# Eight filler products on TensorE around the second attention of a four-layer kernel

## What was changed

VectorE fills `squared` with ones as its first instruction and counts that on `pads_ok`, so the waits for all of the pads go from 5 to 6 and `warm_up` waits for 1. `warm_up` now takes products of 128 x 128 by 128 x 512 of `squared` into all of bank X2; nothing reads them. It is called twice with 4, in front of and behind `turn_attention(1)`.

```diff
+            def filler_rows():
+                v.memset(squared[:, :], 1.0).then_inc(pads_ok, 1)
+
...
+            filler_rows()
             zeros_and_ones()
             channel_mask()
...
                 if u == 0:
-                    pe.wait_ge(pads_ok, 5)
+                    pe.wait_ge(pads_ok, 6)
...
             def warm_up(n):
 
-                pe.wait_ge(pads_ok, 5)
+                pe.wait_ge(pads_ok, 1)
                 for _ in range(n):
-                    mm(bank["X2"][:, 0:2 * P].rearrange("p (a n) -> p a n", n=P), ident_b[:, :],
-                       ident_b[:, None, :].broadcast_to((P, 2, P)), start=True, stop=True)
+                    mm(bank["X2"][:, :], squared[:, 0:P], squared[:, :], start=True, stop=True)
...
             mix_first(0, free=None)
             mix_first(1, free=(ctx_ok, 0))
+            warm_up(4)
             turn_attention(1, free=(diag0_ok, 0, 2))
+            warm_up(4)
             cond_turned(0, 0, free=(att_dve[1], 0, 3))
             repeat_attention(1, free=(att_dve[1], 0, 7))
```

## The program it belongs to

```python
def cond(x, embedding, W0, b0, W1, b1, W2, b2, weight, bias_k):      # layers 0, 2 and 3
    h = gelu(embedding @ W0 + b0)
    h = gelu(h @ W1 + b1)
    att = softmax(h @ W2 + b2)
    agg_w = einsum('bk,koi->boi', att, weight[..., 0])
    agg_b = att @ bias_k
    return einsum('boi,bih->boh', agg_w, x) + agg_b[:, :, None]

x = x + L0_ffn(cond(x, cond_128, ...), ...)        # base product and 2 of 8 low-rank experts
x = x + L1_ffn(L1_cond(x, cond_128, ...), ...)     # convolution of 9 taps, then the same form
x = x + L2_ffn(cond(x, cond_128, ...), ...)        # quantized gate, up and down
x = x + L3_ffn(cond(x, cond_128, ...), ...)        # base product and mapped experts
```

## Baseline

| | before |
|---|---|
| median of 3 runs | 160.86 us (159.46 to 161.02) |
| the profiled execution's own time | 160.69 us |
| span of its slowest core (core 6) | 158.8 us |
| spans of the 8 cores | 154.8 to 158.8 us |
| TensorE (PE) busy | 138.1 us, 87% |
| VectorE (DVE) busy | 119.9 us, 76% |
| ScalarE (ACT) busy | 103.2 us, 65% |
| GpSimd (POOL) busy | 76.0 us, 48% |
| chain that ended last | PE 52%, DVE 13%, DMA 13%, ACT 9% |

### One profiled run, no edit

How to read it: one execution, slowest core, us unless ns; L and a number is a source line. 1 busy time by engine, 2 the same in 40 slices (tenths; PEclk the granted TensorE clock), 3 DMA queues, 4 the chain that set the end, 5 groups by cost and what they waited for, 6 DMA issues and landing times.

```text
span 158.8 us, 2767 instructions; the slowest of 8 cores (154.8 to 158.8 us)
## 1 busy us (share of the span) xinstructions
PE 138.1 (87%) x793; PEld 104.4 (66%) x796; DVE 119.9 (76%) x392; ACT 103.2 (65%) x213; POOL 76.0 (48%) x85
## 2 busy tenths in 40 slices
PE   0248779999999996999999589889799999999992
PEld 0247669888988784878776356565475768568861
DVE  4028836779998849999999578999989996827571
ACT  3288805357799983976697577996584787561210
POOL 5344624564886826404072537565172554296300
PEclk9999999999999999999999959999999999999999
DMA  4999999996970058739866947890040004003003
GB/s 118 211 251 280 306 279 267 322 306 157 277 215 4 2 127 248 217 46 203 120 141 221 227 97 54 132 210 14 4 91 0 0 0 95 2 0 132 0 4 132
DMA packets 21554, 21.88 MB, mean 138 GB/s; under 512 B 11680, under 2 KB 14051, under 8 KB 21539
## 3 DMA queue, kind: packets, MB, share of 16 engines
q1 hardware_dynamic: 21539, 21.70, 54.9%
HBM read 18.11 MB, written 1.06 MB: 121 GB/s over the span
## 4 chain that ended last, share of the span: by engine, by line
PE 52%; DVE 13%; DMA 13%; ACT 9%; issue 7%; POOL 2%; SPq 2%; DVEq 0%; ACTq 0%; POOLq 0%
DMA wslot<-in_wd 6%; PE X L1674 6%; PE X L1819 4%; DMA wslot<-in_w 4%; PE YA L315 3%; PE HB L1734 3%; DMA wd<-whole 3%; PE YA L316 3%; PE YA L317 3%; PE U L1781 3%; PE G L1781 3%; PE HB L1738 2%; ACT wgu L718 2%; DVE hw L1171 2%; PE YB L315 2%
## 5 line engine op out<-in xcount | busy, mean ns | idle before, releaser
L524 POOL TENSOR_TENSOR w_both<-wslot,w_both 128x648 fp32r<-128x648 f32 (+1 forms) x12 | 18.8, 1575 | 15.2 <-ACT w_both L704 15.2
L575 POOL TENSOR_TENSOR late<-gu 128x344 f32<-128x344 f32 x16 | 14.8, 935 | 13.7 <-DVE gu L1307 7.4
L560 POOL TENSOR_TENSOR x<-x,bias 128x512 f32<-128x512 f32 x12 | 15.4, 1295 | 2.6 <-PE X L1674 2.4
L1781 PE MATMUL U<-wgu,q_t 128*128 128x344 bf16 x64 | 12.9, 328 | 1.0 <-DVE gu L1307 1.0
L1781 PE MATMUL G<-wgu,q_t 128*128 128x344 bf16 x64 | 12.6, 321 | 0.4 <-DVE gu L1298 0.4
L704 ACT ACTIVATE w_both<-wslot 128x648 fp32r<-128x648 f32 (+1 forms) x12 | 8.8, 740 | 4.6 <-DMA wslot<-in_w 4.2
L315 PE MATMUL YA<-w_both,c_hi 128*128 128x512 f32 x24 | 11.2, 466 | 0.0
L315 PE MATMUL YB<-w_both,c_hi 128*128 128x512 f32 x24 | 10.6, 440 | 0.0
L1674 PEld LDWEIGHTS X<-bd,x 128*128 128x128 f32 x64 | 10.2, 227 | 0.5
L1734 PE MATMUL HB<-w_both,c_hi 128*128 128x272 f32 (+1 forms) x48 | 9.8, 328 | 0.5 <-ACT c_hi L748 0.4
L1819 PE MATMUL X<-wd,q_t 128*128 128x512 bf16 (+1 forms) x41 | 10.0, 379 | 0.2
(11 more groups left out here) (257 smaller groups left out, 415.5 us busy)
## 6 DMA issues: line engine op xcount, KB each, us to landing
wslot<-in_w SPq DMA_DIRECT2D x8, 324.0 KB, 6.9
late<-in_wgu SPq DMA_DIRECT2D x10, 256.0 KB, 5.7
wgu_s<-scales SPq DMA_DIRECT2D x4, 344.0 KB, 9.9
wslot<-in_w SPq DMA_DIRECT2D x4, 328.0 KB, 6.2
wgu_s<-in_wgu SPq DMA_DIRECT2D x5, 256.0 KB, 11.9
x<-in_x SPq DMA_DIRECT2D x4, 256.0 KB, 7.9
wslot<-in_b SPq DMA_DIRECT2D x3, 256.0 KB, 5.0
gu<-in_wgu SPq DMA_DIRECT2D x3, 256.0 KB, 8.4
```

The source lines that it names most:

```text
L524: g.tensor_tensor(lo, wslot[n % WSLOTS][:, 0:w], hi.bitcast(fp32), ALU.subtract).then_inc(w_lo_ok, 1)
L560: g.tensor_tensor(x[:, t, :], x[:, t, :], bias[l][:, :], ALU.add).then_inc(xb_ok[l], 1)
L575: g.tensor_tensor(hh[t % 2][:, c * ICH:(c + 1) * ICH], gu[:, c % 2, 1, :], gu[:, c % 2, 0, :], ALU.mult).then_inc(h_ok, 1)
L1781: last = mm(bank[b][:, 0:ICH], q_t[t % 2][:, k, :], wgu[:, k, at:at + ICH], start=(k == 0), stop=(k == KH - 1))
```

## Forecast, written ahead of the run

TensorE was taken to bound the slowest core from 21 to 45 us, at 1.2 GHz until about 30.5 us. An earlier clock gains 2.8 us, less 0.8 leaves 2.0, of which 1.4 arrive: 160.9 - 1.4 = 159.5 us (156.8 to 162.2, 8 of 10).

## Timing with the edit

Faster: a run takes 1.5% less time than it did.

| | before | with the eight fillers |
|---|---|---|
| median of 20 runs | 161.12 us (159.15 to 162.77) | 159.70 us (156.53 to 167.47) |
| ratio, 95% interval | 1 | 0.9854 (0.9813 to 0.9895) |
| profiled execution: its own time | 160.69 us | 160.3 us |
| spans of its cores | 154.8 to 158.8 us | 152.2 to 158.6 us |

The ratio is taken from undisturbed runs and stands for 0.0146 x 161.12 = 2.4 us, while the medians of all runs lie 1.4 us apart.

What follows compares the result with a forecast made beforehand.

Steps and rivals of the forecast that it cites:

- The first four cost nothing, since the second transpose waits for VectorE anyway.: TensorE's holes at 18.75 to 20.78 us: four fillers take 1.7 us, end at 20.5 us, before VectorE's release at 20.78 us.
- The second four cost 0.9 us at 2.4 GHz or 1.7 us, fully on the path; the sum used 1.7 us.: From 21.0 us, in front of the first turned mix: four fillers add 0.9 us or 1.7 us to the path.
- VectorE's fill is free.: At the start: the 128 x 512 fill costs nothing, as TensorE waits for its first load until 5.2 us.
- TensorE is then busy without a hole, and the clock rises at about 22.7 us.: TensorE busy from 15.5 us, 2.4 GHz from about 22.7 instead of 30.5 us; work from 21.0 us ends 2.8 us earlier.
- 2.0 us are left at 30 us after 0.8 us go to ScalarE and VectorE.: At 30 us: of 2.8 us gained, about 0.8 us go to ScalarE's and VectorE's split of the mix.
- Only 1.4 us reach the end, as a 9 us load and stretches of ScalarE and VectorE take the rest.: Later chain: 1.4 of 2.0 us arrive, given a 9.07 us load, ScalarE and VectorE stretches, near-saturated weight loads before 44 us.
- 159.5 us.: Whole kernel: forecast time, 160.9 - 1.4 us; faster by over 1% 0.43, within 1% 0.38.
- The other side, a slower kernel because fillers fail to raise the clock.: Second four cost 1.7 us before a TensorE-bound stretch, kernel takes 162.5 us; slower by over 1% had chance 0.19.

## Afterwards

### Why the prediction came out right, and which of its steps did not

The main cause of the gain is TensorE's clock. Before, the engine ran at 1.2 GHz until 28.5 to 30.7 us; with the fillers it reached 2.4 GHz between 18.3 and 21.3 us on all eight cores of the first profile. Eight products on x then take 0.91 instead of 1.71 us, and the first base product starts at a median of 26.64 instead of 29.02 us. With the VectorE fill and the counts kept and only the products taken out, the kernel took 160.84 us, a ratio of 1.0036 (0.9959 to 1.0112) to the kernel before: the products, not their surroundings, make the gain. How much of it reaches the end differs from core to core, and that part of the account is less complete.

- *The first four cost nothing, since the second transpose waits for VectorE anyway.* Right. They ended at 19.5 us on the changed kernel's fastest core, that transpose started at 20.05 us, and it was still VectorE that released it.
- *The second four cost 0.9 us at 2.4 GHz or 1.7 us, fully on the path; the sum used 1.7 us.* Right in kind, but mis-sized in the sum: they took 0.68 us at 2.4 GHz, 1.0 us less, and 1.33 us on a core where the clock was still down. With them taken out and the first four kept, cores with an undisturbed clock needed 152.9 instead of 154.5 us; the time of the whole kernel was 159.96 against 160.61 us, not told apart.
- *VectorE's fill is free.* Nothing speaks against it: it took 0.48 us at the start (0.96 us), and the kernel with the fill and without the products had the ratio of 1.0036 above, whose interval holds 1.
- *TensorE is then busy without a hole, and the clock rises at about 22.7 us.* This step failed, on the safe side. The clock was up by 21.3 us, before the second four had done anything, and holes remained (0.18 us on the fastest core, 1.25 us on another that was already at 2.4 GHz) without bringing it down. The Trainium skill, "TensorE: Matmul & The Clock Gate", section "Part 1: The HAM clock gate", has the array at either 1.2 or 2.4 GHz by how busy it has recently been, and says that the watch runs freely, so that the point of the rise differs from run to run. The traces agree that it differs: from 18.3 to at most 21.3 us over the cores of one execution, and 25.6 us on two cores of another. That section of the Trainium skill also says that an array which stays busy comes to 2.4 GHz; here the measurement decides against taking that by itself, since TensorE was busy without a hole from 21.0 to about 30.5 us before, at 1.2 GHz.
- *2.0 us are left at 30 us after 0.8 us go to ScalarE and VectorE.* Mis-sized. Two cores that started the first mix's last products at the same time had 2.6 us between them at the first base product, and the medians of eight cores 2.4 us. The wait for ScalarE was there, 1.1 us instead of the 0.8 us for ScalarE and VectorE together. An estimate from these numbers: 2.0 us, and 1.0 us for the cheaper second four, less 0.3 us for the longer wait, give 2.7 us.
- *Only 1.4 us reach the end, as a 9 us load and stretches of ScalarE and VectorE take the rest.* Wrong on some cores and right on others. On the fastest core of each execution, all of it arrived: the last output was stored at 149.8 instead of 152.6 us, 2.8 us earlier. Stretches of ScalarE and VectorE took nothing there, they moved forward with the work that starts them. On the two slowest cores of the changed kernel DMA transfers took everything: these cores started the first base product at 26.80 and 26.39 us, and TensorE then stood idle for 3.77 and 2.67 us before a product that started at 107.94 and 107.38 us, until a transfer had landed. The chain of waits of the slowest core is almost all transfers and their issue from 75 to 107.5 us, among them one of 8.44 us and one of 6.88 us. The eight cores of the kernel before had started that product at a median of 107.87 us. Why the transfers took longer on these two cores than on the others stays open.
- *159.5 us.* The median was 159.7 us, 1.4 us less than before; the ratio of 0.9854 stands for 2.4 us. That the number came so close is in part luck: the gain at 30 us was larger than forecast, and what the end kept of it lies between nothing and all, by the core.
- *The other side, a slower kernel because fillers fail to raise the clock.* It did not happen to the change. Its parts were seen on single cores: with all eight fillers two of eight cores of another execution were still at 1.2 GHz until 25.6 us and started the first base product at 29.1 and 29.2 us, as late as the kernel before. That a whole kernel becomes slower by it is not shown: the second four alone gave a ratio of 1.0092 (1.0036 to 1.0149) but a median of 161.00 us beside 161.75 us, and thirty-two narrow products of 64 columns 1.0106 (0.9998 to 1.0214), an interval that reaches 1.

Whether the second four earn their place is open. With eight fillers 14 of 16 profiled cores had their clock up by 22.5 us, with the first four alone 11 of 16, one of which lost it at once; that is too few cores to tell. On a late core the second four cost 1.33 us for a rise 3 us sooner.

### What to carry to other kernels

Before a stretch in which TensorE sets the pace, read the duration of one known product there and of the same one later: 0.43 against 0.23 us shows a clock that is still down even where the granted clock of the row says 1.00. Wide products put into a hole in which TensorE waits for another engine anyway cost nothing here and brought the clock up on 11 of 16 cores; those put on the path behind it cost their full length, and the first group should be tried alone. Whether a gain at the head of a chain arrives at the end can differ from core to core of one execution (2.8 us on one, nothing on two others here). Look at the same late instruction on all cores of both traces, and at the slowest ones above all, as they set the time.

### What the runs showed of the hardware that was not expected

The granted clock falls to half for stretches of 3.41 us, on some cores and not on others. In the changed kernel's first profile the fastest core had none before the end and spanned 152.2 us; another, core 3, had two and spanned 158.4 us. Core 3's TensorE in front of them, and its busy times within them:

```profile
88.60 0.27 PE L1562 MATMUL X<-ident,wscale 128*4 128x128 f32 x1 [2.31 <-DVE winv L1078]
107.38 1.89 PE L1822 MATMUL X<-wd,q_t 128*128 128x512 bf16 x4 [2.67 <-DMA q_t<-late]
```

```profile
90.00:93.40 3.40, 3.06 (x14) 1.61 (x14) 2.64 (x7) 3.40 (x10) 2.17 (x3) 0.50 0.52 107
107.10:110.50 3.40, 3.12 (x11) 1.46 (x12) 1.77 (x6) 0.77 (x2) 0.00 (x0) 0.50 0.00 0
```

The first fall came 1.4 us behind a wait of 2.31 us for VectorE, the second at the end of a wait of 2.67 us for a transfer. The wait ahead of the first ended 2.4 us later than on the fastest core (88.60 against 86.22 us), before any fall. So the falls are in part a mark of the hold-ups and not their cause: a stretch of 3.41 us at half the clock can cost at most 1.7 us (an estimate, half of it), and core 3 was 5.8 us behind by 107.38 us. A fall without a long wait beside it can be priced from two cores of the same execution: core 5 had one at 60.8 us, core 0 had the same 1.48 us wait ahead of it and none. Core 5 started the first base product 0.14 us earlier and the router's product at 119 us 1.27 us later, so the fall goes with 1.4 us.

Over all timed executions of the changed kernel, the median span of a core was 153.45 us at a mean granted clock of 0.997 or more and 155.9 us between 0.985 and 0.991, 2.45 us apart, the falls and the waits that they come with taken together. The clock is not all of it: with the first four fillers alone one core spanned 157.7 us at a mean granted clock of 1.0, behind a wait of 3.32 us for the same transfer (q_t<-late).

The clock can also be lost right after it was won: one core without fillers and one with the first four alone were at 2.4 GHz at 21 to 22 us and then at 1.2 GHz until 29.0 and 28.8 us, through work that kept TensorE busy all the time. The second four alone and the narrow fillers had one such core each; with all eight wide fillers none of 16 profiled cores did this.
